# Masked attention with residual and layer norm: the full-array product of each tile moved ahead of its attention product

### What is the reference?

```python
q = split_heads(x @ Wq); k = split_heads(x @ Wk); v = split_heads(x @ Wv)
sim = einsum('bhid,bhjd->bhij', q, k) * 64 ** -0.5
sim = where(adj[:, None], sim, -finfo.max)
out = einsum('bhij,bhjd->bhid', softmax(sim), v)     # heads joined again
x = layernorm(x + out @ Wo + bo)
```

### Which lines change?

In each tile the full-array products stand ahead of `att` in the order, not behind it. The product that began a pass (`v` 3 or `o` 3) moves into tile 0; the table is spread anew, so that tiles 2 to 7 hold one product each; the copies of the attention's result (`raw`) move behind tile 0's work; and the transpose of the maxima (`mt`) stands ahead of the last attention of the pass before. The amount of work is the same.

```diff
@@ -24,20 +24,21 @@
 
 
 
-    begin = {0: [("v", 3)], 1: [("o", 3)]}[pp]
     extra = {
-        0: {0: [("prj", 0)], 2: [("prj", 1)], 3: [("prj", 2)], 4: [("prj", 3)], 5: [("o", 0)], 6: [("o", 1), ("o", 2)]},
-        1: {0: [("agg", 0), ("prj", 0)], 2: [("v", 0)], 3: [("prj", 1), ("scale", 0)], 4: [("v", 1), ("scale", 2)],
-            5: [("prj", 2), ("prj", 3), ("scale", 4)], 6: [("v", 2), ("scale", 6)]},
+        0: {0: [("prj", 0), ("v", 3)], 2: [("prj", 1)], 3: [("prj", 2)], 4: [("prj", 3)], 5: [("o", 0)], 6: [("o", 1)], 7: [("o", 2)]},
+        1: {0: [("prj", 0), ("o", 3), ("agg", 0)], 2: [("prj", 1)], 3: [("v", 0), ("scale", 0)], 4: [("prj", 2), ("scale", 2)],
+            5: [("v", 1), ("scale", 4)], 6: [("prj", 3), ("scale", 6)], 7: [("v", 2)]},
     }[pp]
-    order = [("att_before", 7), ("raw", 0), ("mt", 0)] + begin
+    order = [("mt", 0), ("att_before", 7)]
     for j in range(8):
         order += [("max", (j, 0)), ("s", (j, 0)), ("s", (j, 1)), ("max", (j, 1))]
-        if j:
+        order += extra.get(j, [])
+        if j == 0:
+            order.append(("raw", 0))
+        else:
             order.append(("att", j - 1))
         if j == 1:
             order += [("l", 0), ("l", 1)]
-        order += extra.get(j, [])
         if j % 2 == 0:
             order.append(("conv", j))
     return order
```

### Where does the old version spend its time?

The page is one execution under the profiler, slowest core; times in us unless marked ns, Lnnn a source line. Parts: engine busy times, 40 slices in busy tenths (PEclk is TensorE's granted clock), DMA queues, the critical chain, the costliest instruction groups (busy, mean ns, idle before and its releaser), DMA issues.

```text
span 968.0 us, 13315 instructions
## 1 busy us (share of the span) xinstructions
PE 884.2 (91%) x4504; PEld 452.1 (47%) x4504; DVE 778.2 (80%) x1840; ACT 573.1 (59%) x906; POOL 668.1 (69%) x237
## 2 busy tenths in 40 slices
PE   6899999989999899998999989998999989999874
PEld 2444454444545454454544545444444445445433
DVE  4889877888788887888787887878877887788596
ACT  4556757456774576646676475754767457662651
POOL 0057596947979299774979749695697938979514
PEclk9999999999999999999999999999999999999998
DMA  4300021000320013000140001400023000200021
GB/s 157 99 22 23 12 88 44 23 12 12 106 81 13 20 44 120 23 23 11 45 130 12 22 12 44 131 23 12 12 69 106 23 22 1 88 1 1 1 87 44
DMA packets 39825, 43.97 MB, mean 45 GB/s; under 512 B 1744, under 2 KB 35664, under 8 KB 39760
## 3 DMA queue, kind: packets, MB, share of 16 engines
q1 hardware_dynamic: 39760, 43.13, 13.9%
HBM read 34.73 MB, written 8.39 MB: 45 GB/s over the span
## 4 chain that ended last, share of the span: by engine, by line
PE 71%; DVE 18%; ACT 5%; issue 4%; DMA 1%; DVEq 0%; SPq 0%; ACTq 0%
PE ot_ps L315 22%; PE ps L299 12%; PE ps L335 11%; PE ps L325 7%; DVE ps L460 6%; PE ps L363 6%; PE ps L343 6%; PE ps L303 4%; DVE ps L439 4%; PE ps L353 3%; DVE staged L483 2%; ACT probs L618 2%; ACT staged L639 2%; DVE y L491 2%; DVE stats L495 1%
## 5 line engine op out<-in xcount | busy, mean ns | idle before, releaser
L793 POOL TENSOR_TENSOR psums<-psums,probs 128x2048 f32<-128x2048 f32 x90 | 410.1, 4557 | 59.5 <-ACT probs L618 51.9
L618 ACT ACTIVATE probs<-ps 128x512 f32<-128x512 f32 x512 | 287.1, 596 | 205.2 <-DVE ps L439 199.7
L460 DVE CUSTOM_DVE_ANT_0 ps<-ps,mask_n 128x512 f32<-128x512 f32 x512 | 341.8, 711 | 57.1 <-PE ps L325 57.0
L439 DVE TENSOR_TENSOR ps<-ps,mask_t 128x512 f32<-128x512 f32 x512 | 322.5, 697 | 9.9 <-PE ps L303 9.9
L299 PE MATMUL ps<-staged 64*128 64x512 f32 x1536 | 230.7, 404 | 31.1 <-ACT probs L618 8.7
L315 PE MATMUL ot_ps<-probs,v_sb 128*64 128x512 f32 x1024 | 247.2, 606 | 0.3
L793 POOL TENSOR_TENSOR psums<-probs 128x2048 f32<-128x2048 f32 x15 | 68.8, 4585 | 182.1 <-PE ps L353 129.0
L299 PEld LDWEIGHTS ps<-staged 64*128 64x128 f32 x1536 | 145.1, 187 | 82.5 <-issue 32.2
L325 PE MATMUL ps<-staged 64*128 64x512 f32 x512 | 124.3, 477 | 20.6 <-DVE mx L460 10.7
L315 PEld LDWEIGHTS ot_ps<-probs,v_sb 128*64 128x64 f32 x1024 | 62.7, 136 | 115.4 <-issue 95.2
L325 PEld LDWEIGHTS ps<-staged 64*128 64x128 f32 x512 | 51.7, 184 | 132.1 <-issue 58.5
(11 more groups left out here) (65 smaller groups left out, 617.4 us busy)
## 6 DMA issues: line engine op xcount, KB each, us to landing
xt_sb<-in_xt_dram SPq DMA_DIRECT2D x16, 512.0 KB, 3.5
adj_u<-in_adj_dram SPq DMA_DIRECT2D x32, 256.0 KB, 6.2
adj_u<-in_adjt_dram SPq DMA_DIRECT2D x32, 256.0 KB, 2.7
y<-in_x_dram SPq DMA_DIRECT2D x8, 1024.0 KB, 5.8
out_dram<-y SPq DMA_DIRECT2D x16, 512.0 KB, 2.9
wq<-in_wq_dram SPq DMA_DIRECT2D x1, 256.0 KB, 2.6
wk<-in_wk_dram SPq DMA_DIRECT2D x1, 256.0 KB, 5.7
wv<-in_wv_dram SPq DMA_DIRECT2D x1, 256.0 KB, 7.6
```

The lines of the kernel that those rows point to most:

```text
L439: nc.vector.tensor_tensor(out=banks[h][:], in0=banks[h][:], in1=mask_t[:, j, f * HALF:(f + 1) * HALF], op=ALU.add).then_inc(S["masked"], 1)
L460: nc.vector.tensor_tensor_reduce(out=banks[h][:], in0=banks[h][:], in1=mask_n[:, i, f * HALF:(f + 1) * HALF], scale=1.0, scalar=-3.0e38, o ...
L618: nc.scalar.activation(probs[j % RING][:, h, f * HALF:(f + 1) * HALF], banks[h][:], ACT.Exp, scale=SCALE).then_inc(S["p_ready"], 1)
L793: nc.gpsimd.tensor_tensor(out=psums[:], in0=(probs[0] if j == 1 else psums)[:], in1=probs[j % RING][:], op=ALU.add).then_inc(S["sum_done"], 1)
```

### How long did it take before?

| | |
|---|---|
| time of the profiled execution | 969.91 us |
| its span | 968.0 us |
| granted TensorE clock, share of full | 0.989 |
| TensorE (PE) busy | 884.2 us, 91% |
| VectorE (DVE) busy | 778.2 us, 80% |
| GpSimd (POOL) busy | 668.1 us, 69% |
| ScalarE (ACT) busy | 573.1 us, 59% |
| DMA | 45 GB/s over the span |
| chain that ended last | PE 71%, DVE 18%, ACT 5%, issue 4%, DMA 1% |

### What was expected?

TensorE, busy 91% of the span, was taken to bound the kernel. Losses of 14.1 us a batch against 10.5 made some 25 us over seven batches, less a few for the transpose: about 21 us slower, 989 us, between 972 and 1004.

### Did it help?

Run time went up by 1.7%.

The kernel after takes 985.82 us (median of 4 runs, 984.83 to 986.65) against 969.02 us (965.34 to 974.26) for the kernel before on the same chip: a ratio of 1.0169, 95% interval 1.012 to 1.0217. It is slower, and the time lies in the forecast range.

A forecast was written before the change was run, and what follows sets the result against it.

The forecast's parts named there:

- TensorE sets the time, and loses it in short waits inside the tiles: Whole kernel before the change: TensorE bounds it, busy 91% of the span, and its losses are short waits inside tiles.
- The loss in the tile behind a projection (0.78 us) or an output product (1.02 us) goes: Score part behind such a product: VectorE must still empty its bank; the attention in between lets it finish, ending the loss.
- A new wait of 1.01 us: Product right behind its scores: waits until its bank, the first score block's, is masked and exponentiated; 1.01 us, from tile 0.
- One batch lost 10.5 us before, and would lose 14.1: Before: seven tiles at 0.78, three at 1.02, two tiles 0 at 1.01 us; after: fourteen tiles at 1.01 us.
- The balance: Over seven full batches: 3.6 us more each, some 25 us, less a few microseconds regained; about 21 us slower.
- the earlier transpose of the maxima: Transpose taken ahead of the last attention: its rows are ready earlier, which gives a few microseconds back.
- The other side: New wait at products only about 0.5 us: fourteen cost 7 us against 10.5, some 944 us; faster by over 1%: 0.09.

### Why was the prediction right?

The main cause of the slower time: a full-array product (projection, values or output) that stands directly behind its tile's scores gets the PSUM bank of the first score block, and TensorE waits until VectorE has masked that block and ScalarE has taken its exponential. After the change these waits come to 72.9 us, against 8.4 us before. The time rose by 16.8 us only, because other losses went: the tiles of one batch lost some 11.7 us before, most of it behind projections and output products, and 13.7 us after. Putting each product ahead of the attention and changing nothing else made the kernel 2.1% slower; the rest of the change without that made it 0.8% faster; and with the products of tiles 2 to 7 one place earlier than in the kernel after, between the second score block and the second maxima, where they get a bank that is emptied sooner, the waits fell to 12.7 us and the kernel took 942.62 us.

A batch is two passes of eight tiles, 0 to 7. A tile's score part (first maxima, two score blocks, second maxima) takes 2.52 us when nothing holds it; what is said here to be lost is the time over that, from the first maxima to the attention or the product behind the score part.

- *TensorE sets the time, and loses it in short waits inside the tiles.* Right. The other engines' busy times stayed within 3 us, and the time moved with what TensorE lost in the tiles.
- *The loss in the tile behind a projection (0.78 us) or an output product (1.02 us) goes.* Right for tiles 2 to 7 of the trace after: behind a projection the two score blocks start 0.92 us apart, 1.23 us before. The reason given, that VectorE has still to empty the product's bank, fits the projection. Behind an output product TensorE waits 0.74 us at the second maxima, for VectorE to reduce the first ones, which it reaches late because of that product.
- *A new wait of 1.01 us comes at each of fourteen tiles of a batch, values products included.* The mechanism was right; the size, taken from tile 0, was too large. In the trace after, tile 0 of the first pass lost 1.00 us and that of the second 0.92, but tiles 2 to 7 lost 0.78 to 0.90 us. Over one batch the fourteen came to about 12.1 us and not 14.1.
- *One batch lost 10.5 us before, and would lose 14.1.* Both ends were off. Before, tile 0 of the second pass was charged twice, as a tile 0 and as one behind an output product, 2.03 us, and lost 1.73; tile 1 behind it was charged 0.78 us and lost 2.05 (4.25 us from 554.86 and 4.57 us from 561.02, less 2.52). With 0.1 us in each tile 2, which was charged nothing, the batch lost about 11.7 us. After, a loss was missed: in tile 1 of the second pass the second maxima wait 1.35 us for VectorE, which is still at the output product and the statistics of tile 0, and the tile takes 4.13 us (570.80 to 574.93), 1.61 over. That makes 13.7 us, and a difference of 2.0 us. That 14.1 came so near to it is luck: 2.0 us too much for the new wait and 1.6 us left out all but cancel.
- *The balance: 3.6 us a batch and 25 us in all, less a few for the earlier transpose of the maxima, so 21 us.* From transpose to transpose the two passes of a batch took 58.03 and 57.69 us before, 58.32 and 60.03 us after: 2.63 us more a batch, of which 2.0 are accounted for above; the other 0.6 us was not followed. The second pass pays nearly all of it: three of its products are values products, behind which nothing was lost before. The medians differ by 16.8 us. The few microseconds for the transpose were there: 7.0 us of waits for its rows are gone, one wait of about 1 us a batch, which is part of the 1.73 us that tile 0 of the second pass lost before.
- *The other side: a wait of only 0.5 us would make the kernel faster, 944 us.* It did not come, since 0.78 us was the least that any of these tiles lost in the batch read. The chain behind the wait has no slack: VectorE was idle when each of these tiles began.

### What carries over to other kernels?

Where banks go round in a fixed turn, the place of an instruction in the order also chooses whose bank it inherits: count the places back and ask when that holder is emptied, before moving work that looks free to move. An instruction that covers a wait has a worth that its own row doesn't show; the attention covered the exponential here. And a bank that is freed early helps only if the engine that must empty it again is not put off by the same move: with the two products of tile 0 moved one place earlier too, VectorE came late to them, the next tile's scores waited for it, and the kernel took 969.38 us and not 942.62.

### What did the runs show of the hardware?

In the run with every product one place earlier, that of tile 0 too, the scores of tile 1 wait for VectorE, and behind such a wait the granted clock fell. From the view of windows of that kernel (us, then PE, PEld, DVE, ACT and POOL busy, the granted clock, the DMA share and GB/s):

```profile
506.40:509.00 2.60, 0.79 (x7) 0.36 (x6) 2.09 (x6) 2.51 (x4) 1.02 (x1) 1.00 0.54 179
510.20:513.40 3.20, 3.20 (x14) 1.46 (x12) 3.00 (x5) 2.13 (x4) 0.00 (x0) 0.51 0.26 82
```

TensorE worked 0.79 us of 2.60, and a microsecond later it was granted 0.51 of its clock, the lower level of 1.2 GHz; the attention there took 2.75 us, against 1.94 us at the full 2.4 GHz. So a wait of 1.81 us cost more than itself. Over the whole profiled execution the granted clock was 0.965, against 0.992 in the kernel after. The Trainium skill's page TensorE: Matmul & The Clock Gate, Part 1, says that the clock has a full and a half level, the half one when the engine has been idle; the trace agrees on the two levels, 1.00 ahead of the wait and 0.51 behind it, and TensorE had been idle for 1.81 us. The shorter waits of the kernel after, 0.7 us at each product, brought no such fall: from 518.6 to 561 us, over tiles 2 to 7 of a pass, its granted clock was 1.00.
